# Four token steps laid between the units of an input projection

## The chip, the cores and the metric

The kernel runs on one core of a Trainium2 chip. Time is device time in microseconds (us) from the start of the program to its end on that core. A profiled execution adds a trace of every instruction; its time is given beside the span of the trace.

## The reference, cut to what matters

The reference takes a batch of 8 images of 512 channels and 32 x 32 pixels through four residual layers, each on a group-normalised input. The layer that the change touches is the second, a selective scan:

```python
xz = silu(einsum('oc,bchw->bohw', in_proj_w, x) + in_proj_b)      # 512 -> 1536 channels
x_ssm, res, gate = split(xz, 3, axis=1)
xf = silu(depthwise_conv3(x_ssm.reshape(B, 512, 1024)) + dw_b)    # along the 1024 tokens
x_h = gather(xf.reshape(B, 2, 256, 1024), perm)                   # tokens in scan order, per head
dbc = einsum('oc,bcn->bon', dbc_w, xf) + dbc_b                    # 34 rows: dt, B, C of 2 heads
dt, B_t, C_t = softplus(dbc[:, :, 0]), dbc[:, :, 1:9], dbc[:, :, 9:]
y_h = selective_scan(x_h, dt, -exp(A_log), B_t, C_t, Dparam)      # 8 states, 1024 steps
y = gather(y_h, inverse_perm) * silu(gate) + res
out = silu(einsum('oc,bchw->bohw', out_proj_w, y) + out_proj_b)
```

`silu(gate)` stands on a gate that went through silu once already. The first layer is a local correlation with a 1x1 convolution, the third and fourth are 1x1 convolutions.

## The kernel before, in words

The program writes one instruction stream for each engine by hand; engines wait for each other through semaphores (`wait(eng, name, m, n)`: at least n increments of `name` in image m). Each stream has a function `image(m, z, last)`, called for image 0, then in a loop of three turns with two images each, then for image 7. An engine's instructions run in the order in which its function writes them.

Within an image TensorE (PE) computes the input projection as 24 units, q0 to q23 (`in_unit`). A unit gives 128 output channels for 512 tokens: 12 matmuls of 128 x 512 (4 slices of input channels, each with high and low halves of a 16-bit split) into one PSUM bank of 512 numbers per partition. `in_bank[q]` says which bank. ScalarE (ACT) takes each bank out with silu (`in_evac(q)`, line 544); for units 8 to 15, the gate, it applies silu a second time in place (line 548). Units 0 to 7 are the part that goes into the scan: two units make one channel block k (0 to 3) of all 1024 tokens.

For each block k:

- VectorE (DVE) runs the three-tap convolution, lines 996, 998 and 1000, into one of two halves of a buffer (`conv_out`, which lies in `res`). It waits for units 2k and 2k+1 to be taken out, and from k = 2 for token step k-2, which frees the half.
- ScalarE applies silu in place (`conv_silu(k)`, line 552).
- TensorE runs the token step `tokens(k)`: 8 matmuls of 34 columns (`w_dbc`, 32-bit, two passes each) that accumulate dt, B and C of all tokens in bank 0, and 8 transposes that put the tokens on the partitions, in two banks (`tok_banks`).
- ScalarE copies the two banks to `rows` (`tok_evac(k)`, line 557).

After token step 3, VectorE and ScalarE make the softplus of dt (lines 1005 to 1031), GpSimd (POOL) scatters the rows to DRAM in scan order (line 405, 16 indirect DMAs), SyncE loads them back (line 331), and VectorE makes masks (lines 1160 to 1164). Only then can TensorE run the sums of the scan, `scan_sums(0)`. The units that stand between token step 3 and `scan_sums(0)` fill this time; the ones that are left are laid in later gaps of the scan (`filler`).

Before the change TensorE's order in this part is: units 0 to 7, token steps 0 to 3, units 8 to 17, `scan_sums(0)`. ScalarE's order is: q0 to q3, silu 0, q4, q5, silu 1, q6, q7, copy 0, silu 2, copy 1, silu 3, copy 2, softplus, copy 3, q8 to q17.

The functions that the change touches:

Of the kernel before, what the change touches and what calls it, by code (L numbers as in the profile page):

```python
# [13 lines left out]
KC = C // P  # L14
# [67 lines left out]
def build(nc, d):  # L82
    at, packed = constants()
    with ExitStack() as ctx:
# [93 lines left out]
        tok_banks = ((4, 5), (6, 3))  # L178
        yt_banks = ((3, 4), (5, 6), (3, 4), (3, 4))
        dh_bank = lambda c: 5 + (c // 2) % 2  # L180
        in_bank = (3, 4, 0, 1, 2, 3, 1, 2) + (1, 2) * 7 + (1, 3)
        out_bank = (0, 1, 2, 5, 6, 3, 4, 0)
        l2_bank = (3, 4, 0, 1, 2, 5, 3, 4)
        l0_bank = (0, 1, 2, 5, 3, 4, 0, 1)
# [42 lines left out]
        def wait(eng, name, m, n):  # L227

            if n:
                eng.wait_ge(s[name], m * per[name] + n)  # L230
# [24 lines left out]
        def is_first(m):  # L255
            return isinstance(m, int) and m == 0
# [197 lines left out]
        def _(eng):  # L454
# [95 lines left out]
            def conv_silu(m, k):  # L550
                wait(eng, "conv_mac", m, 3 * k + 3)
                act(conv_out[:, k % 2, :], conv_out[:, k % 2, :], ACT.Silu).then_inc(s["conv_act"], 1)  # L552
# [8 lines left out]
            def image(m, z, last=False):  # L561
                pfac, qfac, pT, qT = scratch(z)
                wait(eng, "conv_pad", m, 1)
                for q in range(8):
                    in_evac(m, q)
                    if q in (3, 5):
                        conv_silu(m, (q - 3) // 2)
                fill = iter(range(8, 24))

                def filler(n):  # L570
                    for _ in range(n):
                        in_evac(m, next(fill))

                tok_evac(m, 0)
                conv_silu(m, 2)
                tok_evac(m, 1)
                conv_silu(m, 3)
                tok_evac(m, 2)

                wait(eng, "sp_dve", m, 1)  # L580
                act(sm[:, 4, :], sm[:, 3, :], ACT.Exp, scale=-1.0).then_inc(s["sp_act"], 1)
                wait(eng, "sp_dve", m, 2)
                act(sm[:, 6, :], sm[:, 5, :], ACT.Ln).then_inc(s["sp_act"], 1)
                tok_evac(m, 3)
                filler(10)

                def scan_decays(h):
                    wait(eng, "fac_mm", m, 2 * h + 2)
                    act(gam[32 * h:32 * h + 8, :], ps[7][32 * h:32 * h + 8, 320:328], ACT.Exp,
                        scale=par[32 * h:32 * h + 8, 60:61]).then_inc(s["fac_gam"], 1)  # L590

                def scan_exp(h, n):
                    factor = (pfac, qfac, arg8[:, :, :].rearrange("p a s -> p (a s)"))[n]
                    wait(eng, "fac_arg", m, 3 * h + n + 1)
                    act(factor, factor, ACT.Exp).then_inc(s["fac_exp"], 1)

                def scan_factors(h):

                    for half in range(2):
                        wait(eng, "fac_tp", m, 4 * h + half + 1)  # L600
                        act(pT[:, half * HALF:(half + 1) * HALF], ps[3 + half][:, :], ACT.Copy,
                            scale=const("keep")[:, h:h + 1]).then_inc(s["fac_ptq"], 1)
                    for half in range(2):
                        wait(eng, "fac_tp", m, 4 * h + half + 3)
                        act(qT[:, half * HALF:(half + 1) * HALF], ps[5 + half][:, :], ACT.Copy).then_inc(s["fac_ptq"], 1)

                def scan_y(h, j):
                    wait(eng, "y_mm", m, 4 * h + j + 1)
                    act(yscan[:, h, 2 * j:2 * j + 2, :], ps[3 + j % 2][:, :].rearrange("p (c d) -> p c d", c=2),
                        ACT.Copy).then_inc(s["y_ev"], 1)  # L610

                scan_decays(0)
                for n in range(3):
                    scan_exp(0, n)
                filler(2)
                scan_factors(0)
                filler(1)

                scan_decays(1)
                scan_y(0, 0)  # L620
                scan_exp(1, 0)
                scan_y(0, 1)
                scan_exp(1, 1)
                scan_y(0, 2)
                scan_y(0, 3)
                scan_exp(1, 2)
                scan_factors(1)
                filler(2)
                for j in range(4):
                    scan_y(1, j)  # L630
                filler(1)
                if not last:
                    normalize(m + 1, 0, 0, X[1 - z])
                    normalize(m + 1, 0, 1, X[1 - z])
                    out_evac(m, 0)
                    out_evac(m, 1)
                    normalize(m + 1, 0, 2, X[1 - z])
                    out_evac(m, 2)
                    normalize(m + 1, 0, 3, X[1 - z])
                    for u in range(3, 8):  # L640
                        out_evac(m, u)
                else:
                    for u in range(8):
                        out_evac(m, u)
                for k in range(KC):
                    normalize(m, 2, k, X[z])
                if last:
                    for k in range(KC):
                        normalize(m, 3, k, X[z])
                else:  # L650
                    shifts_copy(m + 1, 0)
                    shifts_copy(m + 1, 1)
                    normalize(m, 3, 0, X[z])
                    normalize(m, 3, 1, X[z])
                    l0_evac(m + 1, 0)
                    l0_evac(m + 1, 1)
                    normalize(m, 3, 2, X[z])
                    l0_evac(m + 1, 2)
                    normalize(m, 3, 3, X[z])
                    for u in range(3, 8):  # L660
                        l0_evac(m + 1, u)
                    for k in range(KC):
                        normalize(m + 1, 1, k, X[1 - z])
# [590 lines left out]
        def _(eng):  # L1254
# [94 lines left out]
            def image(m, z, last=False):  # L1349
                first = is_first(m)  # L1350
                pfac, qfac, pT, qT = scratch(z)

                def in_unit(q, ready=lambda k: None):
                    part, o, c = in_unit_at(q)
                    if q < 4 and not first:
                        wait(eng, "l3_add", m - 1, (3, 4, 5, 6)[q])
                    elif q == 4 and not first:
                        wait(eng, "l3_add", m - 1, 7)
                    elif q in (5, 6, 7):
                        wait(eng, "in_evac", m, (1, 4, 5)[q - 5])  # L1360
                    elif q > 7:
                        wait(eng, "in_evac", m, q - 1)
                    for k in range(KC):
                        ready(k)
                        ins = passes("in", (0, 2, 1)[part] * KC + o, 1, k, c, in_bank[q], k == 0, k == KC - 1)
                    ins.then_inc(s["in_done"], 1)
# [1 line left out]
                if first:  # L1368
                    eng.wait_ge(s["w_lo_in"], KC)
                in_unit(0, lambda k: wait(eng, "gn_split1", m, k + 1))  # L1370
                for q in range(1, 8):
                    in_unit(q)
                fill = iter(range(8, 24))

                def filler(n):
                    for _ in range(n):
                        in_unit(next(fill))

                def tokens(k):

                    wait(eng, "conv_act", m, k + 1)
                    if k == 0:
                        wait(eng, "in_evac", m, 3)
                        if not first:
                            wait(eng, "l3_add", m - 1, 8)
                    if k == 1:
                        wait(eng, "in_evac", m, 6)
                    if k >= 2:
                        wait(eng, "tok_ev", m, k - 1)
                    for t in range(NT):  # L1390
                        lhsT = conv_out[:, k % 2, t * P:(t + 1) * P]
                        ins = mm(ps[0][:, t * HEADS * J:(t + 1) * HEADS * J], lhsT, w_dbc[:, k, :],
                                 k == 0 and t == 0, k == KC - 1)
                        if k == KC - 1 and t == NT - 1:
                            ins.then_inc(s["dbc_mm"], 1)
                    for t in range(NT):
                        ins = eng.transpose(ps[tok_banks[k % 2][t // 4]][:, (t % 4) * P:(t % 4 + 1) * P],  # L1397
                                            conv_out[:, k % 2, t * P:(t + 1) * P], ident)
                    ins.then_inc(s["tok_mm"], 1)

                for k in range(KC):
                    tokens(k)
                filler(10)
                def scan_sums(h):

                    wait(eng, "fac_mv", m, 4 * h + 4)
# [241 lines left out]
```

## Time and profile before

| what | value |
|---|---|
| time, median of 3 runs | 2133.77 us (2129.75 to 2135.34) |
| time of the profiled execution | 2122.78 us |
| its span | 2120.9 us |
| busy share of the span: PE, PEld, DVE, ACT, POOL | 89%, 48%, 51%, 41%, 19% |
| mean granted clock of TensorE | 0.911 of full speed |

PE is TensorE's matmuls, PEld its weight loads, which run beside them. The granted clock is the share of full speed that the chip lets TensorE run at: 1.0 is 2.4 GHz and 0.5 is 1.2 GHz. A busy TensorE at half clock does half the work, so busy time and clock have to be read together. Each of the 8 images takes about 248 us; the pattern below repeats in each.

### The profile page before, as it was taken

To read this page: it belongs to the slowest core of one execution; us is meant where nothing else is said; L and a number is where in the kernel's file an instruction comes from. 1 tells how busy PE (TensorE), PEld (TensorE's weight loads), DVE (VectorE), ACT (ScalarE), POOL (GpSimd) and SP (SyncE) were. 2 spreads that over 40 slices of the span, in tenths; PEclk is the share of its full clock that TensorE was granted. 3 is DMA by queue.
4 is the path that set the end of the run, shared out by engine and by line. 5 is a ranking of instruction groups with operands and counts; after the bars stand their busy time and mean duration, and the time that the engine had idled before them with its cause. 6 is when DMAs were issued, how large, how long until landed. Compare 5 with 4: busy or idle time off the path is not lost.

```text
span 2120.9 us, 23362 instructions
## 1 busy us (share of the span) xinstructions
PE 1895.5 (89%) x8558; PEld 1020.9 (48%) x8558; DVE 1091.7 (51%) x2116; ACT 864.4 (41%) x1046; POOL 399.0 (19%) x411
## 2 busy tenths in 40 slices
PE   1459989999999989999899999999899998999977
PEld 0225544555545445455454555454454554555433
DVE  4856466533664447525474336644475254753444
ACT  3345434452435423554244524355235542445221
POOL 0211311032120230122110311203301221103210
PEclk9768999997999989988899889989999888998988
DMA  6201221122101231111211222012311212112100
GB/s 216 53 0 46 79 80 33 40 85 87 49 20 43 80 120 33 41 64 59 82 33 40 85 70 66 17 42 85 119 33 40 69 57 80 33 40 85 62 18 40
DMA packets 119687, 128.60 MB, mean 61 GB/s; under 512 B 50948, under 2 KB 100164, under 8 KB 119311
## 3 DMA queue, kind: packets, MB, share of 16 engines
q1 hardware_dynamic: 105230, 90.58, 13.6%
q0 software_dynamic: 12288, 34.68, 4.9%
q10 hardware_dynamic: 2048, 1.76, 0.3%
q8 instruction: 72, 1.18, 0.2%
q14 instruction: 49, 0.39, 0.1%
HBM read 66.99 MB, written 60.01 MB: 60 GB/s over the span
## 4 chain that ended last, share of the span: by engine, by line
PE 77%; DVE 9%; issue 5%; ACT 5%; DMA 2%; SPq 1%; POOL 1%; DVEq 0%; POOLq 0%; ACTq 0%
PE bank L1256 72%; PE bank L1493 2%; PE bank L1397 2%; PE bank L1436 1%; DVE gate L1056 1%; DVE gate L1054 1%; ACT work L501 1%; ACT res L544 1%; SPq L287 1%; DVE work L1216 1%; DMA w_out<-in_woutt 1%; DVE wmax L736 1%; DVE x_odd L887 0%; DVE res L1000 0%; DVE res L998 0%
## 5 line engine op out<-in xcount | busy, mean ns | idle before, releaser
L1256 PE MATMUL bank<-buf_a,win_hi 128*128 128x512 f16 x1536 | 468.4, 387 | 8.3 <-DVE buf_a L815 8.1
L1256 PE MATMUL bank<-buf_b,w_hi 128*128 128x512 f16 x1024 | 308.3, 383 | 18.3 <-DVE buf_b L815 17.4
L1256 PE MATMUL bank<-buf_a,win_lo 128*128 128x512 f16 x768 | 296.3, 386 | 0.0
L1256 PE MATMUL bank<-gate,w_out 128*128 128x512 f32 x512 | 241.1, 628 | 33.9 <-DVE gate L1056 33.9
L1256 PEld LDWEIGHTS bank<-buf_a,win_hi 128*128 128x128 f16 x1536 | 151.9, 100 | 205.8 <-issue 34.4
L405 POOL DMA_INDIRECT d_scan<-rows,rank x128 | 126.8, 991 | 388.3 <-DVE rows L1031 341.8
L1256 PE MATMUL bank<-buf_b,w_lo 128*128 128x512 f16 x512 | 195.8, 382 | 0.0
L544 ACT ACTIVATE res<-bank,par 128x512 f32<-128x512 f32 x64 | 48.9, 776 | 313.4 <-PE bank L1256 313.3
L1256 PEld LDWEIGHTS bank<-gate,w_out 128*128 128x128 f32 x512 | 100.3, 202 | 153.9 <-issue 126.0
L1256 PEld LDWEIGHTS bank<-buf_b,w_hi 128*128 128x128 f16 x1024 | 100.3, 99 | 138.7 <-DVE buf_b L815 19.2
L1256 PE MATMUL bank<-buf_a,w_hi 128*128 128x512 f16 x512 | 155.1, 385 | 0.0
L422 POOL DMA_INDIRECT rows<-d_y,rank x128 | 121.9, 952 | 172.0 <-DMA d_y<-buf_b 134.1
L1054 DVE TENSOR_TENSOR gate<-bank,gate 128x512 f32<-128x512 f32 x64 | 44.0, 687 | 175.4 <-PE bank L1493 175.4
L363 POOL TENSOR_TENSOR st<-st,minus_half 128x4 f32<-128x4 f32 x32 | 33.1, 1034 | 483.2 <-DVE st L802 351.1
L1256 PEld LDWEIGHTS bank<-buf_a,win_lo 128*128 128x128 f16 x768 | 76.4, 100 | 94.6 <-issue 6.9
L815 DVE TENSOR_TENSOR buf_a<-work,buf_a 128x1024 f16<-128x1024 f32 x64 | 77.7, 1224 | 66.7 <-ACT work L501 66.7
L815 DVE TENSOR_TENSOR buf_b<-work,buf_b 128x1024 f16<-128x1024 f32 x64 | 78.3, 1223 | 60.6 <-ACT work L501 52.4
L1256 PE MATMUL bank<-buf_a 128*128 128x256 f16 (+1 forms) x768 | 82.5, 269 | 21.1 <-DVE buf_a L815 21.1
L1256 PE MATMUL bank<-w_dbc,res 128*128 128x34 f32 x512 | 85.4, 334 | 16.7 <-ACT res L552 16.7
L1256 PE MATMUL bank<-buf_a,w_lo 128*128 128x512 f16 x256 | 98.2, 383 | 0.0
L1256 PE MATMUL bank<-rows,work 128*128 128x256 f32 x256 | 98.0, 479 | 0.0
L1256 PEld LDWEIGHTS bank<-w_dbc,res 128*128 128x128 f32 x512 | 85.4, 259 | 19.7 <-ACT res L552 18.6
(226 smaller groups left out, 2884.1 us busy)
## 6 DMA issues: line engine op xcount, KB each, us to landing
rows<-d_scan SPq DMA_DIRECT2D x16, 1092.0 KB, 5.8
d_y<-buf_b SPq DMA_DIRECT2D x16, 1024.0 KB, 4.4
d_gram<-rows SPq DMA_DIRECT2D x32, 260.0 KB, 2.5
x_even<-in_x SPq DMA_DIRECT2D x16, 512.0 KB, 6.9
x_odd<-in_x SPq DMA_DIRECT2D x16, 512.0 KB, 6.8
out_x<-x_even SPq DMA_DIRECT2D x16, 512.0 KB, 2.9
out_x<-x_odd SPq DMA_DIRECT2D x16, 512.0 KB, 2.6
rows<-d_norm SPq DMA_DIRECT2D x8, 532.0 KB, 3.9
```

The source lines that it names most:

```text
L287: eng.dma_start(v, src[k * P:(k + 1) * P, :]).then_inc(s["w_in_" + name], 16)
L363: eng.tensor_tensor(st[g][:, :, 4], st[g][:, :, 3], minus_half.broadcast_to([P, KC]), ALU.pow).then_inc(s[f"gn_rstd{g}"], 1)
L405: eng.indirect_dma_start(d_scan[h], bass.IndirectOffsetOnAxis(ap=rank[:, h, t:t + 1], axis=0), rows4[:, h, t, :], None).then_inc(s[f"scatt ...
L422: eng.indirect_dma_start(ytok[h][:, t, :], None, d_y[h], bass.IndirectOffsetOnAxis(ap=rank[:, h, t:t + 1], axis=0)).then_inc(s[f"y_in{h}"] ...
L501: act(normed[:, k % 2, :], x[:, k, :], ACT.Identity, bias=st[g][:, k, 5:6], scale=st[g][:, k, 4:5]).then_inc(s[f"gn_norm{g}"], 1)
L544: act(dst, ps[in_bank[q]][:, :], ACT.Silu, bias=par[:, col:col + 1], scale=inv("in")).then_inc(s["in_evac"], 1)
L736: ins = eng.tensor_reduce(wmax[:, col + n:col + n + 1], v, AX.X, ALU.max, apply_absolute_value=True)
L815: TT(gn_lo_of[g][:, k, :], normed[:, k % 2, :], gn_hi_of[g][:, k, :], ALU.subtract).then_inc(s[f"gn_split{g}"], 1)
L1054: TT(gate[:, k, c], ps[yt_banks[k][half]][:, :], gate[:, k, c], ALU.mult).then_inc(s["y_gate"], 1)
L1256: return eng.matmul(out, lhsT, rhs, start=start, stop=stop, skip_group_check=True, **kw)
L1397: ins = eng.transpose(ps[tok_banks[k % 2][t // 4]][:, (t % 4) * P:(t % 4 + 1) * P], conv_out[:, k % 2, t * P:(t + 1) * P], ident)
L1493: ins = eng.transpose(ps[yt_banks[k][t // 4]][:, (t % 4) * P:(t % 4 + 1) * P], ytok[k // 2][:, t, (k % 2) * P:(k % 2 + 1) * P], ident)
```

## The change

The table of banks gives unit 2 bank 6 in place of bank 0. TensorE's and ScalarE's streams of the part are written in another order. The waits on banks follow: unit 2 waits for nothing, and token step 0 waits for unit 1 to be taken out in place of unit 2.

```diff
-        in_bank = (3, 4, 0, 1, 2, 3, 1, 2) + (1, 2) * 7 + (1, 3)
+        in_bank = (3, 4, 6, 1, 2, 3, 1, 2) + (1, 2) * 7 + (1, 3)
...
# scalar, image()
-                for q in range(8):
-                    in_evac(m, q)
-                    if q in (3, 5):
-                        conv_silu(m, (q - 3) // 2)
-                fill = iter(range(8, 24))
+                fill = iter(range(24))
...
+                filler(5)
+                conv_silu(m, 0)
+                filler(1)
                 tok_evac(m, 0)
+                filler(1)
+                conv_silu(m, 1)
+                filler(1)
+                tok_evac(m, 1)
                 conv_silu(m, 2)
-                tok_evac(m, 1)
+                tok_evac(m, 2)
+                filler(1)
                 conv_silu(m, 3)
-                tok_evac(m, 2)
...
                 tok_evac(m, 3)
-                filler(10)
+                filler(9)
...
# tensor, image()
-                    if q < 4 and not first:
-                        wait(eng, "l3_add", m - 1, (3, 4, 5, 6)[q])
-                    elif q == 4 and not first:
-                        wait(eng, "l3_add", m - 1, 7)
+                    if q < 5 and q != 2 and not first:
+                        wait(eng, "l3_add", m - 1, (3, 4, 0, 6, 7)[q])
...
-                for q in range(1, 8):
-                    in_unit(q)
-                fill = iter(range(8, 24))
+                fill = iter(range(1, 24))
...
                     if k == 0:
-                        wait(eng, "in_evac", m, 3)
+                        wait(eng, "in_evac", m, 2)
...
-                for k in range(KC):
-                    tokens(k)
-                filler(10)
+                filler(4)
+                tokens(0)
+                filler(2)
+                tokens(1)
+                filler(1)
+                tokens(2)
+                filler(1)
+                tokens(3)
+                filler(9)
```

`filler(n)` takes the next n units. On TensorE the order is now: units 0 to 4, token step 0, units 5 and 6, token step 1, unit 7, token step 2, unit 8, token step 3, units 9 to 17, `scan_sums(0)`. On ScalarE: q0 to q4, silu 0, q5, copy 0, q6, silu 1, q7, copy 1, silu 2, copy 2, q8, silu 3, softplus, copy 3, q9 to q17. VectorE's, POOL's and SyncE's streams are as before.

ScalarE, before, in image 0. An L544 row takes a unit out of the bank named (bank1 q3, bank2 q4, bank3 q5, bank1 q6, bank2 q7), L552 is the silu of a convolution, L557 a copy of one of the two token banks.

```order
L544 ACTIVATE buf_b<-bank1,par 128x512 [waits in_done]
L552 ACTIVATE res<-res 128x1024 [waits conv_mac]
L544 ACTIVATE buf_b<-bank2,par 128x512 [waits in_done]
L544 ACTIVATE buf_b<-bank3,par 128x512 [waits in_done]
L552 ACTIVATE res<-res 128x1024 [waits conv_mac]
L544 ACTIVATE buf_b<-bank1,par 128x512 [waits in_done]
L544 ACTIVATE buf_b<-bank2,par 128x512 [waits in_done]
L557 ACTIVATE rows<-bank4 128x4x128 [waits tok_mm]
L557 ACTIVATE rows<-bank5 128x4x128
L552 ACTIVATE res<-res 128x1024 [waits conv_mac]
```

The first two silu rows stand one unit behind the units that they need. The changed kernel at the same place, from q3 to the third silu:

```order
L544 ACTIVATE buf_b<-bank1,par 128x512 [waits in_done]
L544 ACTIVATE buf_b<-bank2,par 128x512 [waits in_done]
L552 ACTIVATE res<-res 128x1024 [waits conv_mac]
L544 ACTIVATE buf_b<-bank3,par 128x512 [waits in_done]
L557 ACTIVATE rows<-bank4 128x4x128 [waits tok_mm]
L557 ACTIVATE rows<-bank5 128x4x128
L544 ACTIVATE buf_b<-bank1,par 128x512 [waits in_done]
L552 ACTIVATE res<-res 128x1024 [waits conv_mac]
L544 ACTIVATE buf_b<-bank2,par 128x512 [waits in_done]
L557 ACTIVATE rows<-bank6 128x4x128 [waits tok_mm]
L557 ACTIVATE rows<-bank3 128x4x128
L552 ACTIVATE res<-res 128x1024 [waits conv_mac]
```

Silu 0 moved behind the row that takes out q4 (bank2), silu 1 behind q6 (bank1), and silu 2 behind q7 and the copy of token step 1.

TensorE, before, at the first token step of image 0: `win_hi` and `win_lo` are the halves of the projection's weights, and bank2 is unit 7.

```order
L1256 MATMUL bank2<-buf_a,win_hi 128x512 x2
L1256 MATMUL bank2<-buf_a,win_lo 128x512
L1256 MATMUL bank0<-w_dbc,res 128x34 [waits in_evac,conv_act]
L1256 MATMUL bank0<-w_dbc,res 128x34 x7
L1397 MATMUL bank4<-cst,res 128x128 x4
L1397 MATMUL bank5<-cst,res 128x128 x4
L1256 MATMUL bank0<-w_dbc,res 128x34 [waits in_evac,conv_act]
```

Two token steps follow each other. In the changed kernel, at the first token step, bank2 is unit 4 and bank3 unit 5:

```order
L1259 MATMUL bank2<-buf_a,win_hi 128x512 x2
L1259 MATMUL bank2<-buf_a,win_lo 128x512
L1259 MATMUL bank0<-w_dbc,res 128x34 [waits in_evac,conv_act]
L1259 MATMUL bank0<-w_dbc,res 128x34 x7
L1396 MATMUL bank4<-cst,res 128x128 x4
L1396 MATMUL bank5<-cst,res 128x128 x4
L1259 MATMUL bank3<-buf_a,win_hi 128x512 [waits in_evac]
```

The token step now stands right behind unit 4 and waits for silu 0 (`conv_act`), and a unit of the projection follows it.

## Rows read from the trace of the kernel before

**Rows 1.** The page: busy time by engine, then the chain that ended last.

```profile
PE 1895.5 (89%) x8558; PEld 1020.9 (48%) x8558; DVE 1091.7 (51%) x2116; ACT 864.4 (41%) x1046; POOL 399.0 (19%) x411
...
PE 77%; DVE 9%; issue 5%; ACT 5%; DMA 2%; SPq 1%; POOL 1%; DVEq 0%; POOLq 0%; ACTq 0%
```

**Rows 2.** Timeline, PE, image 1: start, duration, what, [idle before <-releaser].

```profile
412.41 1.87 PE L1256 MATMUL bank<-w_dbc,res 128*128 128x34 f32 x16
414.11 1.07 PE L1397 MATMUL bank<-cst,res 128*128 128x128 f32 x8
415.02 1.87 PE L1256 MATMUL bank<-w_dbc,res 128*128 128x34 f32 x16
...
419.82 3.61 PE L1256 MATMUL bank<-w_dbc,res 128*128 128x34 f32 x16 [2.02 <-ACT res L552]
...
424.98 3.47 PE L1256 MATMUL bank<-w_dbc,res 128*128 128x34 f32 x16
428.25 1.95 PE L1397 MATMUL bank<-cst,res 128*128 128x128 f32 x8
429.99 1.06 PE L1256 MATMUL bank<-buf_a,win_hi 128*128 128x512 f16 x2
```

**Rows 3.** Windows, image 1: stretch, length, busy (count) by engine, PEclk, DMA.

```profile
391.70:412.40 20.70, 20.70 (x97) 9.46 (x96) 10.35 (x11) 7.34 (x9) 0.11 (x1) 1.00 0.13 51
412.40:419.80 7.40, 5.39 (x49) 5.15 (x47) 4.47 (x5) 2.96 (x5) 0.00 (x0) 1.00 0.00 0
419.80:430.00 10.20, 10.18 (x49) 10.12 (x50) 3.34 (x8) 5.10 (x8) 0.00 (x0) 0.50 0.01 2
430.00:433.40 3.40, 3.40 (x9) 1.20 (x8) 1.35 (x9) 3.23 (x5) 0.00 (x1) 0.50 0.01 2
433.60:457.60 24.00, 24.00 (x113) 10.93 (x111) 1.23 (x4) 12.04 (x17) 15.26 (x16) 1.00 0.50 155
```

**Rows 4.** Windows, image 2, the token steps and the units after them.

```profile
672.40:681.80 9.40, 9.40 (x47) 9.36 (x47) 2.90 (x8) 4.67 (x8) 0.00 (x0) 0.50 0.00 0
682.70:708.00 25.30, 25.30 (x119) 11.47 (x118) 2.59 (x12) 14.41 (x21) 15.68 (x16) 1.00 0.41 134
```

**Rows 5.** Waits of PE, whole span: total, times, longest.

```profile
PE bank L1256 <- ACT res L552: 16.7, 8, 2.1
```

**Rows 6.** Timeline, ACT, image 1.

```profile
402.25 0.78 ACT L544 ACTIVATE buf_b<-bank,par 128x512 f32<-128x512 f32 x1 [1.81 <-PE bank L1256]
402.93 1.05 ACT L552 ACTIVATE res<-res 128x1024 f32<-128x1024 f32 x1
...
412.61 0.78 ACT L544 ACTIVATE buf_b<-bank,par 128x512 f32<-128x512 f32 x1 [1.81 <-PE bank L1256]
...
418.71 1.06 ACT L552 ACTIVATE res<-res 128x1024 f32<-128x1024 f32 x1 [2.40 <-DVE res L1000]
419.67 1.07 ACT L557 ACTIVATE rows<-bank 128x512 f32<-128x512 f32 x2
...
434.53 0.78 ACT L544 ACTIVATE gate<-bank,par 128x512 f32<-128x512 f32 x1 [1.27 <-PE bank L1256]
435.34 0.63 ACT L548 ACTIVATE gate<-gate 128x512 f32<-128x512 f32 x1
```

**Rows 7.** Timeline, DVE, image 1.

```profile
392.56 2.72 DVE L977 SCALAR_TENSOR_TENSOR x_even<-bank,par,x_even 128x512 f32<-128x512 f32 x4
...
415.22 0.81 DVE L996 TENSOR_SCALAR res<-buf_b,par 128x1024 f32<-128x1024 f32 x1 [8.71 <-PE bank L1397]
...
453.80 0.68 DVE L1164 TENSOR_TENSOR scan_tmp<-rows,cst 128x512 f32<-128x512 f32 x1
```

**Rows 8.** Timeline, PE, image 1, later in the scan.

```profile
457.64 0.38 PE L1256 MATMUL bank<-mv,cst 128*128 128x128 f32 x2
...
465.11 1.91 PE L1436 MATMUL bank<-cst,x_even 128*128 128x128 f32 x16
468.94 2.05 PE L1256 MATMUL bank<-x_even 128*128 128x128 f32 x16 [1.92 <-ACT x_even L605]
...
543.71 2.07 PE L1256 MATMUL bank<-gate,w_out 128*128 128x512 f32 x2 [2.80 <-DVE gate L1056]
```

**Rows 9.** Windows, image 1, around two later waits of PE.

```profile
465.10:472.00 6.90, 4.98 (x38) 3.98 (x37) 6.01 (x11) 4.26 (x7) 1.96 (x1) 1.00 0.00 0
540.00:542.70 2.70, 0.91 (x10) 0.81 (x7) 2.02 (x5) 0.00 (x0) 0.00 (x0) 1.00 0.00 0
542.80:549.40 6.60, 5.69 (x13) 3.45 (x14) 3.15 (x9) 3.90 (x4) 1.55 (x6) 0.50 0.00 1
```

## The prediction, made before the changed kernel ran

> **What bounds the kernel now.** I read the page first. TensorE is busy for 89% of the span and the chain that ended last runs over it for 77% [rows 1], so a time that TensorE waits, or works at half clock, is nearly all lost. Then I looked at its timeline and at the windows with the granted clock in the part that the change rewrites. In image 1 the eight units run from 391.70 to 412.40 without a gap at full clock, 20.70 us, so a unit is 2.59 us [rows 3]. A token step takes 415.02 - 412.41 = 2.61 us at full clock [rows 2]. After two of them TensorE waits 2.02 us for the silu of the third, and when it resumes at 419.82 the clock is at half: the third step takes 424.98 - 419.82 = 5.16 us, the fourth 5.01, and the units behind them are slow until 433.4 [rows 2, 3]. The wait comes once in each of the 8 images, 16.7 us in all, 2.1 us each [rows 5].
>
> From unit 0 to the scan's first sums at 457.64 [rows 8] image 1 takes 66.0 us. Eighteen units and four token steps at full clock are 18 x 2.59 + 4 x 2.61 = 57.0 us; the wait is 2.0; half clock from 419.8 to some 433.5 loses half of 13.7 us, 6.8. That adds up to 65.8, so nothing else is lost here. In image 2 the clock returns within the first unit behind the steps, between 681.80 and 682.70, and about 10.3 us were slow [rows 4], a loss of 5.1. Two of the eight images are of this kind, six of the other: on average 6.4 us of clock and 2.1 of wait, 8.5 us an image.
>
> That is what the change can win: 8 x 8.5 = 68 us, if the steps between the units kept the clock and brought no wait.
>
> **The change: four waits for one.** ScalarE works off its stream in the order written, and in the changed order each silu stands behind the taking out of the very unit that TensorE runs just before the token step. Token step 0 stands behind unit 4 and waits for silu 0, and silu 0 stands behind the taking out of unit 4, which waits for unit 4 to end. Everything in between is then bare on TensorE, though VectorE had finished the convolution long before. Each link has a row:
>
> - From TensorE's last matmul to the start of the taking out: 412.61 - 412.41 = 0.20 us [rows 2, 6].
> - From there to the silu behind it: 402.93 - 402.25 = 0.68 us [rows 6].
> - From the start of the silu to the token step: 419.82 - 418.71 = 1.11 us [rows 2, 6].
>
> Token step 0 therefore waits 0.20 + 0.68 + 1.11 = 1.99 us. Step 1 has the same chain with unit 6: 1.99. Step 2 stands behind unit 7, and between the taking out and silu 2 stands the copy of step 1, 1.07 us [rows 6], so it waits 3.06. Step 3 stands behind unit 8, which is a gate unit: its second silu comes first, 434.53 + 0.81 + 0.63 [rows 6], so 0.20 + 1.44 + 1.11 = 2.75. The sum is 9.8 us, against 2.1 before: **+7.7 us an image**. The order alone forces these waits. Bounds: a silu that had nothing ahead of it would still cost 1.11 us, four of them 4.4 us; with a copy ahead of each they would be 4 x 3.06 = 12.2.
>
> VectorE is not late. The third convolution takes 418.71 - 415.22 = 3.5 us after token step 0 [rows 6, 7]; behind that step now stand two units, a wait and a token step, about 9.8 us, before ScalarE comes to silu 2. The fourth needs unit 7 taken out; before silu 3 stand a copy, silu 2, token step 2 and unit 8, over 7 us. Both are hidden; if the cover went, 3.5 us each would be the price.
>
> **The change: the clock.** Here before shows no row for a token step alone between units, so I bound it. Price of a step that loses the clock: the step takes 5.1 in place of 2.6, +2.5, and the units behind it run at half until the clock returns, 3.4 us in image 1 and under 0.9 in image 2 [rows 3, 4], which loses 1.7 or 0.4; I take 1.2. That is 3.7 us a step. From below none of the four loses it: 0. From above all four do and the return is late: 4 x 4.2 = 16.8 an image. The nearest rows are these. A wait of 1.92 us between transposes and 128 x 128 matmuls left the clock at full [rows 8, 9]. The wait of 2.02 us behind two token steps lost it [rows 2, 3], and so did a wait of 2.80 us that ended at 543.71 [rows 8, 9]. A changed step has a wait of 2.0 to 3.1 us and directly behind it 1.7 us of the same 34-column matmuls as in the row of 2.02; this is nearer to the rows that lost it. Between the steps stand two units, one and one, long enough at half clock for it to return. I take three of four steps: 3 x 3.7 = 11.1, less the 6.4 lost before: **+4.7 us an image**.
>
> The Trainium skill (Perfetto Trace Analysis, Matmul Optimizations) says that the matmul engine scales its power with utilization, so matmuls should run back to back in batches. Rows 3 agree, rows 8 show a wait that cost nothing; taken strictly, the rule makes every one of the four waits cost the clock, which is the second case below.
>
> **The change: nine fill units.** From the end of the fourth step's 34-column matmuls (428.25) to the end of VectorE's masks (454.48) pass 26.2 us [rows 2, 7], through softplus, scatter and load, none of which changes. Before, TensorE came to the sums 3.2 us later (457.64), so the wait was hidden. Now 26.2 us face the step's transposes and nine units. At full clock these are 0.9 + 23.3 = 24.2, a wait of 2.0 us; when the last step is slow they are 1.74 + 23.3 + 1.2 = 26.2, and no wait is left. With three steps of four slow I take **+0.5 us**; the bounds are 0 and 2.0.
>
> **Banks, other queues.** Unit 2 in bank 6 and its dropped wait are worth nothing: VectorE had done the adds that it waited for by 395.3 [rows 7], and unit 2 starts at 391.7 + 5.2 = 396.9; if that cover went, an add is 0.7 us. The order of POOL's and SyncE's queues is as before: the scatters and loads start behind the fourth step and move with it. The work after the sums is the same.
>
> **Sum.** 7.7 + 4.7 + 0.5 = 12.9 us an image, 103 us for eight. On the profiled execution this is 2122.8 + 103 = 2226 us (span 2120.9 to 2224). The median of the runs of before is 11 us above that execution, so for the median I expect 2237 us, 4.8% slower.
>
> **Rivals** (times for the median, from 2133.8).
>
> *All four steps lose the clock*, and it returns late. For it: each wait is about as long as the one that did it before, and the third and fourth are longer. Against: the row of 1.92 us. 7.7 + 16.8 - 6.4 + 0 = 18.1 an image, 2279 us at its most; with the usual return 7.7 + 14.8 - 6.4 = 16.1, 2263 us.
>
> *Units between the steps keep the clock*, at all or all but one step. For it: two thirds of the stretch are dense units now, and the two token steps at 412.4 ran at full clock. Against: the waits above. With none lost 7.7 - 6.4 + 2.0 = 3.3 an image, 2160 us; with one lost 7.7 + 3.7 - 6.4 + 1.5 = 6.5, 2186 us.
>
> *Faster: the waits shrink and the clock holds.* If ScalarE's silu overlapped the end of the unit, a wait p is left at each step, and the section takes 57.0 + 4p + 2.0 against 65.5 before. It decides at p = 1.6 us: below that the change wins. At p = 1.1, the silu alone, it is 2.1 us an image faster, 2117 us. Against it stands the order: a unit's taking out is ahead of each silu and takes 0.68 us before the silu can start.
>
> *The change does not do what it says*: the two streams could still run as before if units ran ahead of token steps, but TensorE takes its matmuls in order, so I give that nothing.
>
> **How the numbers follow.** Two or three steps lose the clock: 0.60 (2211 us with two, 7.7 + 7.4 - 6.4 + 1.0 = 9.7; 2237 with three). All four: 0.20 (2263 and up). None or one: 0.14 (2160 to 2186). Faster: 0.04, and in between, no change: 0.02. The predicted time is that of the likeliest, 2237. The range reaches from a little under two steps with an early return, 2198, to all four, 2265; under it lie the cases of none or one and the faster ones, over it the late returns, about 0.2 together. A difference under 0.3%, 6 us, could not be told from no change here. Faster 0.04, same 0.02, slower 0.94.
>
> **What would show it right or wrong.** TensorE's waits for the silu should rise from 16.7 us in 8 to about 78 us in 32, in lengths of about 2.0, 2.0, 3.1 and 2.8. If the windows show the token steps at half clock in two to four places of each image, with full clock between, the clock's term stands; if the steps take 2.6 us each, it falls and the time is near 2160. A wait ahead of the sums appears only where the fourth step was fast. The forecast is wrong as a whole if the waits are under 1.6 us and the clock holds.

## The result, and the profile of the changed kernel

| | before | after |
|---|---|---|
| median of 10 runs | 2125.11 us (2110.95 to 2135.34) | 2184.91 us (2172.24 to 2194.73) |
| profiled execution | 2122.78 us, span 2120.9 | 2195.75 us, span 2193.9 |
| mean granted clock, profiled execution | 0.911 | 0.909 |

The changed kernel is slower: ratio 1.028, interval 1.0243 to 1.0316, which is 59.8 us between the medians. The forecast had +103 us, 2237, and a range that began at 2198. So the direction was right, and the time lies below the range. The profiled execution of the changed kernel is its slowest, and the one of before is close to its median, so 73.0 us lie between the two traces where 59.8 us lie between the medians.

The page of after, busy time by engine and then the chain that ended last, answers to [rows 1]:

```profile
PE 1910.4 (87%) x8558; PEld 1012.7 (46%) x8558; DVE 1092.3 (50%) x2116; ACT 862.1 (39%) x1046; POOL 399.4 (18%) x411
...
PE 76%; DVE 8%; ACT 7%; issue 6%; DMA 2%; POOL 1%; SPq 1%; DVEq 0%; ACTq 0%; POOLq 0%
```

The page shows little: TensorE is busy 15 us longer, and ScalarE's share of the chain went from 5% to 7%. One has to go to the part that was rewritten. First TensorE's waits over the whole span (total, times, longest), which answer to [rows 5]:

```profile
PE bank L1259 <- ACT res L552: 72.7, 32, 2.8
...
PE bank L1259 <- DVE scan_tmp L1167: 0.2, 1, 0.2
```

The waits for a silu are there, four in each image, 9.1 us an image in place of 2.1. The wait ahead of the scan's sums is not: 0.2 us in all. TensorE's timeline in image 2 (start, duration, what, [idle before <-releaser]) shows them one by one, as [rows 2] did for before:

```profile
690.20 0.38 PE L1259 MATMUL bank<-buf_a,win_lo 128*128 128x512 f16 x1
690.41 0.59 PE L1259 MATMUL bank<-buf_a,win_hi 128*128 128x512 f16 x2
690.85 0.38 PE L1259 MATMUL bank<-buf_a,win_lo 128*128 128x512 f16 x1
693.23 1.94 PE L1259 MATMUL bank<-w_dbc,res 128*128 128x34 f32 x16 [2.00 <-ACT res L552]
695.01 1.07 PE L1396 MATMUL bank<-cst,res 128*128 128x128 f32 x8
...
703.15 1.97 PE L1259 MATMUL bank<-w_dbc,res 128*128 128x34 f32 x16 [1.89 <-ACT res L552]
...
708.23 0.38 PE L1259 MATMUL bank<-buf_a,win_lo 128*128 128x512 f16 x1
711.40 1.97 PE L1259 MATMUL bank<-w_dbc,res 128*128 128x34 f32 x16 [2.79 <-ACT res L552]
713.20 1.81 PE L1396 MATMUL bank<-cst,res 128*128 128x128 f32 x8
...
721.02 1.98 PE L1259 MATMUL bank<-w_dbc,res 128*128 128x34 f32 x16 [2.47 <-ACT res L552]
722.83 1.22 PE L1396 MATMUL bank<-cst,res 128*128 128x128 f32 x8
```

All four waits have the lengths that the order forces. But all four blocks of 34-column matmuls take under 2.0 us, the duration at full clock; only the transposes behind the third, and less those behind the fourth, are stretched (1.81 and 1.22 in place of 1.07). The windows of the same image (stretch, length, busy by engine, PEclk, DMA) say the same:

```profile
690.90:713.40 22.50, 15.82 (x104) 10.74 (x103) 8.78 (x8) 7.89 (x11) 0.00 (x0) 1.00 0.00 1
713.40:716.80 3.40, 3.40 (x13) 2.10 (x12) 0.00 (x0) 1.09 (x2) 0.00 (x0) 0.50 0.00 0
716.80:723.60 6.80, 4.33 (x31) 3.17 (x30) 0.54 (x3) 3.63 (x4) 0.00 (x0) 1.00 0.00 0
723.60:727.00 3.40, 3.40 (x11) 1.39 (x10) 1.70 (x11) 3.16 (x6) 0.00 (x0) 0.50 0.01 2
```

Steps 0 and 1 kept the full clock of 2.4 GHz over two waits of 2.00 and 1.89 us. Steps 2 and 3 lost it, but late: the half clock (1.2 GHz) falls on transposes and on the unit behind, 3.4 us at each. In image 1 of the same execution the same four waits cost far more. TensorE's timeline there:

```profile
429.84 3.43 PE L1259 MATMUL bank<-w_dbc,res 128*128 128x34 f32 x16 [2.00 <-ACT res L552]
...
443.08 3.06 PE L1259 MATMUL bank<-w_dbc,res 128*128 128x34 f32 x16 [1.89 <-ACT res L552]
...
454.65 3.63 PE L1259 MATMUL bank<-w_dbc,res 128*128 128x34 f32 x16 [2.79 <-ACT res L552]
...
465.53 1.97 PE L1259 MATMUL bank<-w_dbc,res 128*128 128x34 f32 x16 [2.48 <-ACT res L552]
```

Three steps start at half clock, and 23.8 us of the part run at it. The windows of the whole part, from unit 0 to the sums, for images 1 to 7 of after:

```profile
414.80:493.20 78.40, 69.25 (x313) 39.52 (x312) 20.79 (x35) 30.33 (x42) 15.57 (x17) 0.85 0.17 56
678.20:748.70 70.50, 61.35 (x313) 32.94 (x312) 20.85 (x35) 30.33 (x42) 15.97 (x17) 0.95 0.18 61
931.00:1001.50 70.50, 61.36 (x312) 33.36 (x313) 20.53 (x35) 30.32 (x42) 15.94 (x17) 0.95 0.18 62
1183.30:1253.90 70.60, 61.45 (x313) 33.03 (x312) 20.93 (x35) 30.34 (x42) 15.63 (x17) 0.95 0.18 61
1435.80:1506.30 70.50, 61.36 (x313) 32.82 (x313) 20.80 (x35) 30.33 (x42) 15.62 (x17) 0.95 0.18 62
1685.90:1762.80 76.90, 67.74 (x313) 37.55 (x312) 20.87 (x35) 30.33 (x42) 15.98 (x17) 0.87 0.16 56
1944.70:2015.30 70.60, 61.61 (x313) 32.66 (x311) 20.80 (x35) 30.39 (x43) 15.59 (x17) 0.95 0.19 63
```

Five images are cheap (70.5 to 70.6 us, clock 0.95), two dear (78.4 and 76.9 us), and image 0, with 83.2 us, is dear too. Two parts of before stand against them, those of images 1 and 2:

```profile
391.70:457.60 65.90, 63.88 (x313) 37.01 (x312) 20.74 (x35) 30.67 (x42) 15.57 (x17) 0.90 0.22 73
643.80:708.10 64.30, 62.17 (x313) 36.28 (x312) 20.82 (x35) 30.67 (x42) 15.79 (x17) 0.92 0.20 69
```

The account of the 73.0 us between the two profiled executions: the eight parts together are 61.3 us longer (a mean of 74.0 us in place of 66.3), and 11.7 us lie behind the sums, as much as the rest of image 0 alone, which took 191.1 us at a clock of 0.90 in place of 179.4 at 0.96. Of the 61.3 us, 56.0 are the waits (72.7 - 16.7). Half clock in the part is 13.6 us an image, against 14.0 before, so the clock is worth -0.2 us an image, -1.6 in all. About 7 us are left, 0.9 an image. Three waits more explain most of it: the last matmul before a wait lasts 0.38 us in its row where in a run the next one starts 0.21 us behind it (690.20 and 690.41), and the 34-column matmuls need 1.78 us to the transposes behind a wait (693.23 to 695.01) and 1.70 without one [rows 2]; that is 0.25 us a wait in busy rows.

### The profile page after: what moved, and what is told of

Its sections match the earlier page's. It is cut to its first block, busy times and chain, and to the rows that moved or that the text cites. A ratio compares the mean times of both kernels' runs of the same rounds, so it can differ in the third digit from the quotient of the medians.

```text
span 2193.9 us, 23359 instructions
## 1 busy us (share of the span) xinstructions
PE 1910.4 (87%) x8558; PEld 1012.7 (46%) x8558; DVE 1092.3 (50%) x2116; ACT 862.1 (39%) x1046; POOL 399.4 (18%) x411
## 4 chain that ended last, share of the span: by engine, by line
PE 76%; DVE 8%; ACT 7%; issue 6%; DMA 2%; POOL 1%; SPq 1%; DVEq 0%; ACTq 0%; POOLq 0%
PE bank L1259 71%; PE bank L1396 2%; PE bank L1499 2%; ACT res L552 1%; PE bank L1442 1%; DVE gate L1059 1%; DVE gate L1057 1%; ACT work L501 1%; DMA rows<-d_scan 1%; POOL d_scan L405 1%; ACT res L544 1%; DMA w_out<-in_woutt 1%; DVE work L1219 1%; SPq L287 1%; DVE wmax L739 1%
## 5 line engine op out<-in xcount | busy, mean ns | idle before, releaser
L1259 PE MATMUL bank<-buf_a,win_hi 128*128 128x512 f16 x1536 | 481.2, 397 | 8.2 <-DVE buf_a L818 8.1
L1259 PE MATMUL bank<-buf_a,win_lo 128*128 128x512 f16 x768 | 300.9, 392 | 0.0
L544 ACT ACTIVATE res<-bank,par 128x512 f32<-128x512 f32 x64 | 48.9, 776 | 329.8 <-PE bank L1259 329.7
L1259 PE MATMUL bank<-w_dbc,res 128*128 128x34 f32 x512 | 72.3, 301 | 72.7 <-ACT res L552 72.7
L544 ACT ACTIVATE buf_b<-bank,par 128x512 f32<-128x512 f32 x64 | 49.8, 778 | 193.6 <-PE bank L1259 193.6
L1259 PEld LDWEIGHTS bank<-w_dbc,res 128*128 128x128 f32 x512 | 68.7, 216 | 88.3 <-ACT res L552 59.2
L999 DVE TENSOR_SCALAR res<-buf_b,par 128x1024 f32<-128x1024 f32 x32 | 26.0, 814 | 159.1 <-ACT buf_b L544 159.1
```

The costliest lines, as they stand in the source:

```text
L544: act(dst, ps[in_bank[q]][:, :], ACT.Silu, bias=par[:, col:col + 1], scale=inv("in")).then_inc(s["in_evac"], 1)
L999: TS(dst, src[:, 1:N + 1], w[1], par[:, BCONV + k:BCONV + k + 1], ALU.mult, ALU.add).then_inc(s["conv_mac"], 1)
L1259: return eng.matmul(out, lhsT, rhs, start=start, stop=stop, skip_group_check=True, **kw)
```

## Experiments

The theory to test: the four waits alone make the change slower, through ScalarE's order; TensorE's new order by itself would gain; and the clock cost less than forecast because five images happened to fall at a place in time where the waits are cheap. The rivals: TensorE's order is itself at fault (units that keep the sums late); or the units between the steps hold the clock up wherever the step falls. Each kernel was run beside the kernel before, and the ratio compares those executions, so it need not be the quotient of two medians.

| label | median, us | ratio to before (interval) |
|---|---|---|
| e1_silu_early | 2064.72 | 0.9706 (0.9668 to 0.9744) |
| e2_filled_waits | 2151.7 | 1.0103 (1.004 to 1.0165) |
| e3_before_filled | 2080.81 | 0.9795 (0.9767 to 0.9823) |
| e4_two_early | 2153.16 | 1.0126 (1.0094 to 1.0158) |
| e5_bank_only | 2128.41 | 1.0008 (0.9965 to 1.0051) |
| e6_shift_4 | 2221.8 | 1.0473 (1.0396 to 1.055) |
| e7_shift_8 | 2222.16 | 1.0459 (1.0385 to 1.0533) |
| e8_last_two_early | 2116.95 | 1.0025 (0.9979 to 1.007) |

### e1_silu_early: TensorE's new order with ScalarE's silus one or two units earlier

```diff
# scalar, image(), against after
-                filler(5)
+                filler(4)
                 conv_silu(m, 0)
                 filler(1)
-                tok_evac(m, 0)
-                filler(1)
                 conv_silu(m, 1)
-                filler(1)
-                tok_evac(m, 1)
+                tok_evac(m, 0)
+                filler(2)
                 conv_silu(m, 2)
-                tok_evac(m, 2)
+                tok_evac(m, 1)
                 filler(1)
+                tok_evac(m, 2)
                 conv_silu(m, 3)
+                filler(1)
```

> The changed kernel, with only ScalarE's order written anew: each silu of a convolution stands ahead of the unit that TensorE runs just before the token step (silu 0 behind q3, silu 1 behind q4, silu 2 behind q6, silu 3 behind copy 2 and ahead of q8). TensorE's order stays that of the change. Theory of the waits (the changed kernel lost 60 us because four token steps wait 9.1 us an image for a silu that stands behind a unit's taking out, against 2.1 before, while half clock costs about the same in both): the waits fall from 72.7 us in 32 to under 12 us in all, the part from unit 0 to the sums takes about 60 us an image against 65.3 in the kernel before, and the time is 2125 - 8 x 5 = 2085 us. Rival (laying token steps between units is slow in itself, by the clock or by the nine fill units): the waits go but the time stays above 2125 us.

It took 2064.72 us, 2.9% less than before and 20 us less than expected; it beats both kernels. Its waits of PE:

```profile
PE bank L1259 <- DVE scan_tmp L1167: 8.3, 8, 1.7
...
PE bank L1259 <- ACT res L552: 2.3, 8, 0.3
```

Its windows in image 1, from the first token step past the last and then on to the sums:

```profile
411.30:432.70 21.40, 21.06 (x145) 15.26 (x145) 9.26 (x11) 11.90 (x16) 0.00 (x0) 1.00 0.01 2
432.70:457.00 24.30, 23.54 (x111) 10.52 (x108) 3.10 (x16) 15.21 (x22) 15.45 (x16) 1.00 0.41 134
```

The silu waits fell from 72.7 to 2.3 us. In images 1 to 7 no half clock is left in the part, which takes 58.3 to 59.0 us. Now that the last step is fast, the wait ahead of the sums appears in all 8 images, 1.0 us each. TensorE's order is not at fault: with it and earlier silus the kernel gains 60 us on before, and the place of the silus in ScalarE's order is worth 120 us (2184.91 to 2064.72).

### e2_filled_waits and e3_before_filled: matmuls put into the waits

Both run matmuls of 128x512 into a token bank while the silu is on its way; the step's own matmuls overwrite them and nothing reads them. In e2, 9, 8, 12 and 11 stand ahead of the four steps of the changed kernel; in e3, 9 stand ahead of the third step of the kernel before.

```diff
# tensor, tokens(k); e3 has (0, 0, 9, 0) and is made from before
-                    wait(eng, "conv_act", m, k + 1)
...
+                    for _ in range((9, 8, 12, 11)[k]):
+                        mm(ps[tok_banks[k % 2][0]][:, :], w_hi["in"][:, 0, 0:P], a_hi[:, 0, 0:HALF], True, True)
+                    wait(eng, "conv_act", m, k + 1)
```

> The changed kernel, with 9, 8, 12 and 11 matmuls of 128 x 512 ahead of token steps 0 to 3, into a bank that the step overwrites; their results are not used. They run while TensorE would wait for the silu, so the waits stay but TensorE is busy in them. It measures what half clock costs in the changed kernel. If the clock is lost because of the waits: no half clock in the part, 57.0 + 9.5 us and up to 2 us ahead of the sums, about 68 us an image against some 72 in the changed kernel; 2185 - 8 x 4 = 2150 us. If the 34-column matmuls alone bring half clock, or if it costs nothing: 2185 us as the changed kernel, or a little more.

> The kernel before, with 9 matmuls of 128 x 512 in the one wait ahead of token step 2, into a bank that the step overwrites; their results are not used. If the wait is what brings half clock there: 8 x 6.4 us of clock come back, less about 0.8 us an image of a new wait for silu 3, so 2125 - 45 = 2080 us. If the four token steps in a row bring it by themselves (34 columns a matmul): the clock falls as before and the time stays at 2125 us.

e2 took 2151.7 us and e3 2080.81, both as expected. In e2 the nine matmuls of the first step stand in TensorE's timeline where the wait was, and TensorE does not stop:

```profile
415.04 2.11 PE L1259 MATMUL bank<-buf_a,win_hi 128*128 128x512 f16 x9
417.01 1.97 PE L1259 MATMUL bank<-w_dbc,res 128*128 128x34 f32 x16
```

The window of e2 from there over the other three steps has the full clock:

```profile
416.80:445.00 28.20, 27.82 (x170) 17.47 (x169) 6.88 (x7) 11.05 (x16) 0.00 (x0) 1.00 0.00 1
```

So has the window of e3 that holds its filled wait and the third and fourth steps:

```profile
417.50:431.00 13.50, 12.84 (x106) 11.30 (x105) 7.29 (x9) 7.21 (x10) 0.00 (x0) 1.00 0.00 1
```

In images 1 to 7 of both kernels no half clock is left in the part, though the same 34-column matmuls run. So the half clock belongs to the pauses: the silus come no earlier, and still 33 us (e2 against after) and 44 us (e3 against before) come back. The pair also prices the waits with the clock taken out: the part takes a mean of 67.9 us in e2 and 60.2 in e3 over images 1 to 7, 7.7 us an image for the change's order.

The Trainium skill (Perfetto Trace Analysis, Matmul Optimizations) wants matmuls to run back to back in batches because the engine scales its power with utilization. Both runs agree, even where the matmuls that close the gap compute nothing.

### e4_two_early and e8_last_two_early: which waits cost the clock

e4 lets silus 0 and 1 come early and keeps the waits of 2.8 and 2.5 us; e8 does it for silus 2 and 3, where the last two waits are the ones it should remove.

```diff
# e4, scalar, image(), against after
-                filler(5)
+                filler(4)
                 conv_silu(m, 0)
                 filler(1)
-                tok_evac(m, 0)
-                filler(1)
                 conv_silu(m, 1)
-                filler(1)
+                tok_evac(m, 0)
+                filler(3)
                 tok_evac(m, 1)
# e8, scalar, image(), against after
                 conv_silu(m, 1)
-                filler(1)
-                tok_evac(m, 1)
                 conv_silu(m, 2)
-                tok_evac(m, 2)
+                tok_evac(m, 1)
                 filler(1)
+                tok_evac(m, 2)
                 conv_silu(m, 3)
+                filler(1)
```

> The changed kernel, with silus 0 and 1 ahead of the units as in e1 and silus 2 and 3 left behind them. Theory of the waits: two waits of 2.8 and 2.5 us are left, 42 us in all in 16, so the time is 2185 - 8 x 3.9 = 2154 us, with 10 us either way for the clock. Rival (the alternation costs, not the waits): no more than 10 us below 2185.

> The changed kernel, with silus 2 and 3 ahead of the units as in e1 and silus 0 and 1 left behind them. Theory of the waits: two waits of 2.0 and 1.9 us are left, 31 us in all; 5.2 us an image go, and up to 1.7 come back ahead of the sums, so 2185 - 8 x 4.5 = 2149 us, with 10 us either way for the clock. Rival (the alternation costs, not the waits): no more than 10 us below 2185.

e4 took 2153.16 us, as expected. Its waits of PE:

```profile
PE bank L1258 <- ACT res L552: 42.1, 16, 2.8
```

The part of image 1 in its windows:

```profile
406.60:474.80 68.20, 62.70 (x313) 34.71 (x311) 20.80 (x35) 30.64 (x43) 15.59 (x17) 0.92 0.19 66
```

The two long waits cost 10.2 us of half clock in each of images 1 to 7. In image 0 the same two waits cost 3.4 us; it is the one of the eight that fell at a cheap place, as its windows show, from 152.40 to the end of the part:

```profile
152.40:179.50 27.10, 24.32 (x146) 15.00 (x145) 13.52 (x12) 10.34 (x14) 0.00 (x0) 1.00 0.00 1
179.60:183.00 3.40, 3.40 (x13) 1.87 (x11) 0.00 (x0) 1.09 (x2) 0.00 (x0) 0.50 0.00 0
183.00:214.80 31.80, 27.73 (x139) 13.65 (x137) 23.35 (x72) 19.67 (x27) 8.46 (x9) 1.00 0.22 71
```

e8 took 2116.95 us, 32 us less than expected, and cannot be told from before. The execution that was profiled is the slowest of its ten, so its rows show more half clock than its median run. Its waits of PE:

```profile
PE bank L1259 <- ACT res L552: 32.8, 24, 2.0
```

The part of its last image in the windows:

```profile
1905.10:1967.00 61.90, 58.03 (x314) 31.56 (x312) 20.86 (x35) 30.43 (x42) 14.84 (x17) 1.00 0.20 68
```

In this image two waits of 1.81 us each passed without any half clock, and the part took 61.9 us; in images 1 to 6, with waits of 2.0 and 1.9 us, the part has 6.8 to 13.7 us of half clock. The mean clock of its executions runs from 0.916 to 0.939, in step with their times (2144.65 to 2099.38). The expectation priced the short waits like the average image of after; most executions of e8 did better. How often a short wait is free stays open, since none of the faster executions has a trace.

### e5_bank_only: the banks alone

```diff
# in the kernel before
-        in_bank = (3, 4, 0, 1, 2, 3, 1, 2) + (1, 2) * 7 + (1, 3)
+        in_bank = (3, 4, 6, 1, 2, 3, 1, 2) + (1, 2) * 7 + (1, 3)
...
-                    if q < 4 and not first:
-                        wait(eng, "l3_add", m - 1, (3, 4, 5, 6)[q])
-                    elif q == 4 and not first:
-                        wait(eng, "l3_add", m - 1, 7)
+                    if q < 5 and q != 2 and not first:
+                        wait(eng, "l3_add", m - 1, (3, 4, 0, 6, 7)[q])
```

> The kernel before, with unit 2 in bank 6 and without its wait, orders as before. The prediction gave this nothing; all theories expect 2124 us, within 0.4% of the kernel before, since the part from unit 0 to the sums had no wait on a bank.

2128.41 us, ratio 1.0008: the new banks are worth nothing that shows, and the interval leaves room for 0.5% at most.

### e6_shift_4 and e7_shift_8: the same waits at another place in time

Four or eight matmuls of 128x512, whose results unit 1 overwrites, stand between units 0 and 1 of the changed kernel. They take 0.9 and 1.7 us an image at full clock (0.216 us each, as 0.65 us for three in the rows of units above), 7 and 14 us in all, and change no wait.

```diff
# tensor, in_unit(q), against after; e7 has range(8)
+                    if q == 1:
+                        for _ in range(4):
+                            mm(ps[in_bank[1]][:, :], w_hi["in"][:, 0, 0:P], w_hi["in"][:, 0, 0:HALF], True, True)
```

> The changed kernel, with 4 matmuls of 128 x 512 (0.86 us) between units 0 and 1 of every image, into unit 1's bank, which unit 1 overwrites; their results are not used. In the changed kernel's trace five images had 6.8 us of half clock in the part (70.6 us long) and three had 20 to 30 (77 to 83 us), with the same instructions and the same waits. Theory of the place in time (how much clock a token step costs depends on when it falls, and five images in a row fell cheaply because each came at nearly the same place as the one before): another length of an image spreads them, the part's mean rises from 73 to 75 to 77 us, and the time is 2185 + 7 + 8 x 3 = 2216 us, over 2200. Rival (what a step costs is fixed by the work around it): 2185 + 7 = 2192 us, with most images again at 6.8 us.

> As e6 with 8 matmuls (1.73 us an image). Theory of the place in time: 2185 + 14 + 8 x 3 = 2223 us, and a share of cheap images other than five in eight. Rival: 2199 us, five of eight at 6.8 us.

e6 took 2221.8 us and e7 2222.16, near the theory's 2216 and 2223 and above the rival's 2192 and 2199. The waits of PE in e6:

```profile
PE bank L1259 <- ACT res L552: 72.7, 32, 2.8
```

Three of its parts (images 1, 2 and 3) in the windows:

```profile
411.80:483.20 71.40, 62.25 (x317) 33.88 (x316) 20.81 (x35) 30.34 (x42) 15.58 (x17) 0.95 0.18 62
665.20:742.80 77.60, 68.44 (x317) 38.64 (x316) 20.93 (x35) 30.34 (x42) 15.64 (x17) 0.87 0.16 56
928.40:1003.40 75.00, 65.80 (x316) 36.39 (x316) 20.17 (x35) 30.25 (x43) 14.74 (x16) 0.91 0.17 56
```

One part of e7 in the windows:

```profile
930.50:1009.20 78.70, 69.56 (x321) 39.03 (x320) 20.80 (x35) 30.33 (x42) 15.81 (x17) 0.87 0.16 55
```

The waits are the same to a tenth of a microsecond, and the units still stand between the steps, yet over images 1 to 7 the half clock in the part is 17.6 us an image in e6 and 15.6 in e7, against 11.2 in after, and of these images only image 1 of e6 is as cheap as five images of after were. So the units between the steps do not hold the clock wherever a step falls: with the same waits and the same work around them, the price goes with the place in time. Of the 37 us that either kernel is slower than after, the added matmuls are 7 and 14. Most of the rest goes with the clock: over the whole span half clock grew from 399 us in after to 444 in e6 and 424 in e7, a loss of 22 and 13 us.

The Trainium skill (TensorE: Matmul & The Clock Gate, What's actually happening) says that the watch on TensorE's activity, which sets its clock, runs freely and is not started anew by the kernel, so that the moment of a change depends on where the work falls in it. These two runs agree: the same waits, shifted by 0.9 and 1.7 us an image, met half clock in other places.

## Why the prediction was right and wrong

**The waits: right.** Forecast 1.99, 1.99, 3.06 and 2.75 us; measured 2.00, 1.89, 2.79 and 2.47, and +7.0 us an image where +7.7 was forecast. The chain is the one read from [rows 2, 6]. ScalarE's timeline in image 2 shows it link by link at step 2:

```profile
708.65 0.78 ACT L544 ACTIVATE buf_b<-bank,par 128x512 f32<-128x512 f32 x1 [5.63 <-PE bank L1259]
709.33 1.07 ACT L557 ACTIVATE rows<-bank 128x512 f32<-128x512 f32 x2
710.28 1.06 ACT L552 ACTIVATE res<-res 128x1024 f32<-128x1024 f32 x1
```

The unit's last row on TensorE ends at 708.61 (708.23 + 0.38); the taking out starts 0.04 us later, the copy 0.68 us after that, the silu 0.95 and the step at 711.40, 1.12 us behind the silu: 2.79. The 0.3 us too many at the last two steps have two sources. The first link was counted as 0.20 from the start of the next matmul, where the row of the last one ends 0.16 us later. And at step 2 the copy was counted with its whole 1.07 us, where the silu starts 0.95 us behind it; at step 3 it was the gate's second silu, counted with 0.63 us, where the convolution's silu starts 0.53 us behind it:

```profile
691.26 0.78 ACT L544 ACTIVATE buf_b<-bank,par 128x512 f32<-128x512 f32 x1 [1.81 <-PE bank L1259]
691.94 1.04 ACT L552 ACTIVATE res<-res 128x1024 f32<-128x1024 f32 x1
...
719.39 0.63 ACT L548 ACTIVATE gate<-gate 128x512 f32<-128x512 f32 x1
719.92 1.04 ACT L552 ACTIVATE res<-res 128x1024 f32<-128x1024 f32 x1
```

That step 0 was met to 0.01 us is luck. Its first link took 0.03 us (691.23 to 691.26) in place of 0.20, its last 1.29 (691.94 to 693.23) in place of 1.11, and the two errors cancel.

**The clock: the step that failed.** The prediction sized this term at +4.7 us an image: three of four steps lose the clock at 3.7 us each, less 6.4. Measured: -0.2, since half clock went from 14.0 to 13.6 us an image. In both kernels image 0 has 9.9 us at half clock at the start of its part, ahead of its first token step. Without these the clock cost 6.2 us an image after the change and 6.4 before: the 6.4 of the prediction was right, and its 11.1 was not. The price of a step was at fault more than the count. In five images two steps lost the clock, at 1.7 us each (3.4 us at half clock), so 3.4 us for the image; in the other three it was three or four steps, with 20 to 24 us at half clock, a loss of 10 to 12. That is 1.5 us a step over all 32, where 11.1 for four steps is 2.8.

The price came from image 1 and image 2 of before [rows 2 to 4], where the clock fell just as the step began and two whole steps ran at half. With that order it was steady: in before and in e5 every one of images 1 to 7 has 10.2 or 13.7 us at half clock in the part. It did not carry over to a step between units. In after, e6 and e7 no stretch at half clock behind a pause is longer than 6.8 us, and e6 shows that a shift of 0.9 us an image moves the price. What the units beside a pause contribute, and what its place in time, stays open: no run changes the work around a pause and keeps its place. Less its 7 us of added work, e6 would lie at 2215 us, inside the range, so the time of after was also a matter of where its images happened to fall.

The low bound of the term, zero lost steps, had been worked out, but the range stopped short of one lost step. That the result lies at that rival's time (2186) is chance: the clock cost 6.2 us an image where the rival has 3.7, waits and sums cost less than it has, and the start lay 9 us lower. Of the 43 us between the forecast's 103 and the measured 59.8, this term is 8 x 4.9 = 39 by the two traces.

**The sums: nothing came.** Forecast +0.5 us an image, measured 0.2 us once. From the end of the fourth step's 34-column matmuls (722.83) VectorE's masks ended 25.0 us later, in place of the 26.2 of [rows 2, 7]; with the clock at half behind step 3 the units took that long. The condition named in the prediction holds: where the fourth step and the units behind it are fast, as in e1, the wait is there, 1.0 us an image.

**Banks and queues: right at zero.** e5 shows it for the banks; the order of the queues did not change, and no run tests that term.

**What offset what.** From 103: -39 for the clock, -6 for the waits and -4 for the sums leave 54 us; the 7 us that pauses add in busy rows make the 61.3 of the part, and the 11.7 behind the sums the 73.0 of the profiled pair. Those 11.7 us were in no term. They go with the clock outside the parts, where half clock grew from 264 to 291 us, worth 13 us, and where the change moved nothing but the time at which the work falls; that this moved the clock is argued and was not tested. The medians lie 13 us closer together than the profiled pair, and no trace shows where. The start from 2133.8 us, the median of three runs, added some 9 us against the median of ten.

**The rivals.** "Units between the steps keep the clock" had the nearest time and falls as a mechanism: every image of after lost the clock at two steps or more, and e6 and e7 lost more with the same units in place. "Faster" was rightly low: its condition, a wait under 1.6 us, is what e1 makes, and there the kernel is faster.

## What to carry to other kernels

When two engines' orders are changed together, follow the chain from the last matmul to the next through every instruction that the other engine does first: here the waits were known to half a microsecond from four rows, and moving the silus one or two units earlier turned +60 us into -60. Price a pause of TensorE with two ends, the pause alone and the pause with a whole slow block behind it, and keep both in the range, because one trace shows only where the pauses fell that time, and only with the work that stood around them; in e6 a shift of 0.9 us an image moved the time by 30 us more than the added work. Where a pause cannot be removed, matmuls that compute nothing are a cheap trial of what the clock costs: nine of them gave before 44 us.

## What the runs showed of the hardware that was not expected

A pause of about 2 us has no fixed price. In one execution of after, the pause of 2.00 us ahead of step 0 was followed by 6.8 us at half clock in image 1 and by none in image 2; an e8 part passed two pauses of 1.81 us at a clock of 1.00. Pauses of 2.8 and 2.5 us cost 10.2 us of half clock in seven images of e4, and 3.4 in the other. A loop whose turns take the same time can stay at a cheap or at a dear place for many turns: four images of after in a row took 70.5 to 70.6 us, and in e6, with 0.9 us of work added, five of seven took 77.6 to 77.9.
